# Four layers of attention and experts on eight cores: one graph of steps in place of one per phase, PSUM banks given out by the schedule, queries laid out by bf16 transposes

### Which function is being tuned?

```python
# x (4,256,128) f32, ctx (4,512,128) f32; 16 heads of 8
x = x + L0_xattn(ln(x), ctx, mask)        # keys and values from ctx
x = x + L0_ffn(ln(x), ...)                # 8 experts of 512, top 2, gelu, biases
x = x + L1_xattn(ctx, ln(x), ...)         # causal stairs for the first 128 queries
x = x + L1_ffn(ln(x), ...)                # 8 gated experts of 352, top 2
x = x + L2_xattn(ln(x), ctx, masks, ...)  # masked by key and by a 256x512 table
x = x + L2_ffn(ln(x), ...)                # 8 gated experts of 256, sparse mixer
x = x + L3_xattn(ln(x), ctx, ctx, ...)
x = x + L3_ffn(ln(x), ...)                # conv of 3, self-attention, ln, 8 experts of 512, all weighed, ln

def attention(q, k, v):                   # each of them, per head
    s = einsum('bqhd,bkhd->bhqk', q, k) / sqrt(8)
    return einsum('bhqk,bkhd->bqhd', softmax(s), v)
```

### Which lines change?

The phases go. `plan()` adds every step of the program (loads and stores too) to one graph with an estimate of its time, and `Steps.order()` runs through it once: of the steps that can begin, the one that begins first and, of those, the one with the longest way to the end, corrected by a table of offsets (`LEAD`), comes next on its engine. Each step that writes PSUM asks for one or two banks when it is placed and gets those that came free first; the step that empties them gives them back. Waits follow from the graph: a step waits for the steps it needs and for those that emptied its banks.

Beside that: the projection of the queries gives rows (queries on the partitions, weights put in the order of heads on the chip), the three bf16 parts are written side by side into HQ with strided broadcasts, and four bf16 transposes for each eight heads lay them out, in place of twelve matmuls with tables. The maxima go the same way, for eight heads at a time (two turns for a tile, before four), and one copy of ScalarE takes them over, before one of ScalarE and one of VectorE. Sums, their copy and their division are for eight heads at a time too. The first attention's keys go by store and load as those of the others; the self-attention's keys are turned as the queries are. The expert weights have 10 slots, before 8, and each load waits for the one two before it to have landed. Of the warming matmuls only 24 of 128 columns at the start are left.

```diff
-GROUP = 4
-NG = HEADS // GROUP
-WARM = [0, 2, 2, 2, 2, 2, 0, 2, 4]
+BANKS, BANK = 8, 512
+SLOTS = 10
+LEAD = {
+        "c_kept": 9.4, "divide": 43.0, ("down", 0, 1): -1.6, ("down", 1, 0): -3.8, ("down", 1, 1): -11.1, ("down", 3, 0): -9.1,
+        ("exps", 1, 1): -33.0, "forward_turn": 5.0, "gates": -16.6, "mask_row": -20.4, ("maxima", 2, 1): 5.1, "maxima": -24.9,
...
+}
+class Steps:
...
+    def order(self):
...
+        while ready:
+            best = None
+            for step in ready:
+                e = ENGINE[step[0]]
+                begin = max([free[e]] + [ended[x] if x in self.behind[step] or e == "pe" and ENGINE[x[0]] == "pe" else known[x] for x in self.after[step]])
+                n = sum(k for _, k in self.takes[step])
+                if n:
+                    when = self.room(self.takes[step], bank_free, held)[0]
+                    if when is None:
+                        continue
+                    begin = max(begin, when)
+                want = way[step] + LEAD.get((step[0], *step[1:3]), LEAD.get(step[0], 0.0))
+                if best is None or (begin, -want) < best[:2]:
+                    best = begin, -want, step
...
+            for tenant, mine in self.room(self.takes[step], bank_free, held)[1].items():
+                for b in mine:
+                    held[b] = tenant
...
+            if self.empties[step]:
+                for b in places[self.empties[step]]:
+                    del held[b]
+                    bank_free[b], emptied_by[b] = known[step], step
-                for part, name in enumerate(("q_hi", "q_mid", "q_lo")):
-                    pe.wait_ge(*s[name].at(t + 1))
-                    for j in range(NP // 2):
-                        ins = pe.matmul(query_bank(a, t)[:, j * P:(j + 1) * P], PLACE_Q[:, NP // 2 * g + j, part, :],
-                                        QPARTS[:, part, t * P:(t + 1) * P], start=(part == 0 and j == 0),
-                                        stop=(part == 2), skip_group_check=True)
+            def turn_rows(kind, a, t, g):
+                for j in range(4):
+                    ins = pe.transpose(bank(kind, a, t, g, dt=BF16)[:, tile(j)],
+                                       HQ[:, t, 8 * g + 2 * j:8 * g + 2 * j + 2, :].rearrange("q m c -> q (m c)"), IDB[:, :])
...
-                for j in range(GROUP // 2):
-                    for m in range(2):
-                        ins = pe.transpose(bank(7).bitcast(BF16)[head_rows(m, SPECIAL), j * P:(j + 1) * P],
-                                           HL[:, t, GROUP // 2 * g + j, m, :], IDB[:, :], tile_position=(0, HALF * m))
...
-            def warm(t, i):
-                for _ in range(2):
-                    pe.matmul(bank(1), IDB[:, :], SPECIALS[:, :], start=True, stop=True)
+            def warm():
+                for _ in range(24):
+                    pe.matmul(bank("warm")[:, 0:P], IDB[:, :], IDB[:, :], start=True, stop=True)
+            def room(*tenant):
+                for step in emptied[tenant]:
+                    pe.wait_ge(*done(*step))
+            for kind, *where in order["pe"]:
+                do[kind](*where)
```

More of the change, by code:

```diff
@@ L44 @@
 VW = 9 * HEADS + 24
+BANKS, BANK = 8, 512
 HALF = P // 2
[L46 to L70, removed]
-WARM = [0, 2, 2, 2, 2, 2, 0, 2, 4]
+BLOCKS = 6
+SPECIAL = 112
+MASKED, ALL = SPECIAL + 1, SPECIAL + 5
+QUARTER = 96
+Q_MID, Q_LO, Q_HI = (0, 2), (2, 3), (3, 6)
+K_HI, K_MID, K_LO = (1, 4), (0, 4), (5, 6)
 COLS = {}
@@ L132 @@
[L132 to L204, removed]
@@ new lines, with chunks_of, one_up, units_of @@
+SLOTS = 10
+ATTENTIONS = [(0, 0), (0, 1), (1, 0), (1, 1), (2, 0), (2, 1), (3, 0), (3, 1), (4, 0)]
+FORWARDS = [(0, 0), (0, 1), (1, 0), (1, 1), (2, 0), (2, 1), (3, 0)]
+BIASED_Q = (1, 3, 4)
+BIASED = 3
+PIECES = {0: 6, 1: 6, 2: 6, 3: 2}
+AFTER_POW = {0: 4, 1: 4, 2: 4, 3: 1}
+def chunks_of(l):
+    n = -(-HID[l] // P)
+    return [(e, c, min(P, HID[l] - P * c)) for e in range(NE) for c in range(n)]
+def one_up(l):
+    return l in (0, 3)
+def units_of(l):
+    return len(chunks_of(l)) // 2
+def unit(l, n):
+    return list(enumerate(chunks_of(l)[2 * n:2 * n + 2]))
@@ new lines, in last_chunk, with unit_of, number, numbered @@
+def last_chunk(l):
+    return -(-HID[l] // P) - 1
+def unit_of(l, e, c):
+    return (e * (last_chunk(l) + 1) + c) // 2
+def number(l, t, n):
+    return sum(units_of(x) for x, y in FORWARDS[:FORWARDS.index((l, t))]) + n
+def numbered(v):
+    for l, t in FORWARDS:
+        if v < units_of(l):
+            return l, t, v
+        v -= units_of(l)
+def key_tiles(a, t):
+    if a == 1 and t == 0:
+        places, x = [], 0
+        for k in range(KT):
+            places.append((x, 32 * k))
+            x += P - 32 * k
+        return places, x
+    n = KT if a < 4 else NT
+    return [(P * k, 0) for k in range(n)], P * n
@@ new lines, in keys_in, with before @@
+def keys_in(a):
+    return SK if a < 4 else SQ
+def before(a, t):
+    i = ATTENTIONS.index((a, t))
+    return ATTENTIONS[i - 1] if i else None
+ON = {
+    "pe": "warm keys values turn project query_rows scores shift_rows scores_t sums rows cols out forward_turn route up down "
+          "gates_turn gates_bias conv_turn conv own_keys own_key_rows own_values own_back",
+    "act": "act_load loaded kept high placed_a shifted exps summed c_kept forward_kept act gates_kept k_high k_mid v_kept table "
+           "padded convolved own_k_high own_k_copied_a own_v_kept",
+    "dve": "wide_d root_scale stats scale rest mid low placed_v maxima recip divide added scaled inputs gates h weigh second k_rest k_masked "
+           "k_low mask_row specials spread own_part own own_k_rest own_k_mid own_k_low own_k_copied_v own_rows left left_own affine done",
+    "pool": "zeros identity identity_b wide root parts biased exponentials forward_bias ones numbers fixed stairs unseen own_bias left_bias "
+            "border natural",
+    "sp": "load expert k_store k_place k_special k_mask k_no_mask store",
+}
@@ new lines, with __init__, handle, ends @@
+class Signals:
+    def __init__(self, nc, order):
+        self.nc, self.handles, self.count = nc, {}, {}
+        given = {}
+        for steps in order.values():
+            for step in steps:
+                given[step[0]] = self.count[step] = given.get(step[0], 0) + 1
+    def handle(self, *name):
+        if name not in self.handles:
+            self.handles[name] = self.nc.alloc_semaphore("_".join(map(str, name)))
+        return self.handles[name]
+    def ends(self, kind):
+        return self.handle(kind), 1
+    def done(self, *step):
+        return self.handle(step[0]), self.count[step]
+    def loaded(self, name):
+        return self.handle("load", name), 16
+    def weights(self, l, e):
+        i = NE * l + e
+        return self.handle("expert", i % SLOTS), 16 * (i // SLOTS + 1)
+    def stored(self, a, part):
+        return self.handle("k_store", a, part), 16
+    def keys_placed(self, a):
+        return self.handle("k_place", a), 16 * 8
+    def special(self, b):
+        return self.handle("k_special", b), 32
@@ L214, in go @@
         self.n += 1
-        ins.then_inc(*self.sem.plus(1))
+        ins.then_inc(self.sem, 1)
     def wait(self, but):
-        self.eng.wait_ge(*self.sem.at(self.n - but))
+        self.eng.wait_ge(self.sem, self.n - but)
     def __call__(self, ins):
@@ L226, in build @@
 def build(nc, d, out):
-    ctx = ExitStack()
-    with ctx:
+    order, places, emptied, _, _ = plan().order()
+    signals = Signals(nc, order)
+    done, ends, loaded = signals.done, signals.ends, signals.loaded
+    with ExitStack() as ctx:
         def sb(name, shape, dt=F32):
@@ L300, in build, with bank, two_banks, col @@
         XF = sb("XF", [P, P])
[L302 to L309, removed]
+        PS = ctx.enter_context(nc.psum_tensor("PS", [P, BANKS, BANK], F32))
+        k_parts = nc.dram_tensor("k_parts", [4, 3, P, SK], BF16).ap()
+        def bank(*tenant, dt=F32):
+            b, = places[tenant]
+            return PS[:, b, :] if dt == F32 else PS[:, b, :].bitcast(dt)
+        def two_banks(*tenant):
+            b, c = places[tenant]
+            return PS[:, b:c + 1, :]
+        def col(name, i=0, n=1):
             a = COLS[name][0] + i
-            return C[0:rows, a:a + n]
+            return C[:, a:a + n]
         def row(name):
@@ L315, in row @@
             return R[:, a:a + w]
[L317 to L331, removed]
@@ L497, in query_steps @@
-        def query_steps(steps, a, t, before=None):
-            add = steps.add
-            first = ("f", "n_scale", t)
-            if a:
-                add((a, "stats", t), ("f", "weigh", NE * (t + 1) - 1))
-                add((a, "root", t), (a, "stats", t))
-                add((a, "scale", t), (a, "root", t))
-                first = (a, "scale", t)
-            copies = "dve" if a else "act"
-            add((a, "turn", t), first, *([(*before, HEADS - 1)] if before else []))
```

(143 more changed lines are left out.)

2260 lines of the change are left out of this document (977 added, 1283 removed).

### What did one profiled run look like?

One profiled execution on the slowest core, in us unless ns is written; L12 is line 12 of the kernel. 1 busy time (PEld: TensorE's weight loads), 2 busy tenths in 40 slices (PEclk: granted clock), 3 DMA queues, 4 the chain that ended last, 5 costly groups with the idle time before them and its releaser, 6 DMA issues.

```text
span 365.3 us, 8750 instructions; the slowest of 8 cores (358.6 to 365.3 us)
## 1 busy us (share of the span) xinstructions
PE 315.0 (86%) x3364; PEld 230.8 (63%) x3364; DVE 225.3 (62%) x690; ACT 181.0 (50%) x364; POOL 73.3 (20%) x159
## 2 busy tenths in 40 slices
PE   6898949997799979998999979988998787779794
PEld 3334529864597829976797729856786454444494
DVE  5969756366946474586777464855995763353322
ACT  2465628783276523385327524464246373246273
POOL 9801025010351005010301015010401000010110
PEclk9699979999898979999999967999999999695799
DMA  7990001200077001200055000110075000000000
GB/s 186 321 275 11 4 1 54 72 8 2 1 237 257 2 2 44 75 14 2 2 171 177 2 2 29 62 43 2 0 231 233 2 3 2 0 0 2 0 3 7
DMA packets 11238, 23.18 MB, mean 63 GB/s; under 512 B 1773, under 2 KB 6718, under 8 KB 11070
## 3 DMA queue, kind: packets, MB, share of 16 engines
q1 hardware_dynamic: 10910, 22.50, 19.3%
q10 hardware_dynamic: 288, 0.13, 0.1%
HBM read 21.32 MB, written 1.25 MB: 62 GB/s over the span
## 4 chain that ended last, share of the span: by engine, by line
PE 63%; DVE 18%; issue 10%; ACT 7%; POOL 2%; POOLq 0%; DVEq 0%; ACTq 0%
PE PS L1606 14%; PE PS L1620 8%; PE PS L722 8%; PE PS L697 6%; DVE NM L859 6%; PE PS L648 4%; ACT PT L809 3%; PE PS L627 3%; DVE SEEN L856 2%; PE PS L349 2%; PE PS L1149 2%; PE PS L692 2%; PE PS L738 1%; PE PS L353 1%; DVE XN L335 1%
## 5 line engine op out<-in xcount | busy, mean ns | idle before, releaser
L809 ACT ACTIVATE PT<-PS 128x1024 f32<-128x1024 f32 (+1 forms) x64 | 60.8, 980 | 20.4 <-PE PS L697 17.3
L1620 PE MATMUL PS<-W,H 128*128 128x128 f32 (+1 forms) x352 | 60.4, 280 | 0.3 <-ACT H L1539 0.2
L648 PE MATMUL PS<-KOPS,QOP 128*128 128x512 bf16 x128 | 48.3, 396 | 11.5 <-DVE NM L859 5.5
L859 DVE TENSOR_REDUCE NM<-PS 128x1 f32<-128x512 f32 x80 | 52.4, 684 | 7.0 <-PE PS L648 6.3
L1606 PE MATMUL PS<-XNT,W 128*128 128x128 f32 (+1 forms) x384 | 53.3, 280 | 0.5 <-ACT XNT L1530 0.5
L1620 PEld LDWEIGHTS PS<-W,H 128*128 128x128 f32 (+1 forms) x352 | 50.6, 194 | 2.4 <-ACT H L1539 0.6
L1606 PEld LDWEIGHTS PS<-XNT,W 128*128 128x128 f32 (+1 forms) x384 | 48.6, 191 | 2.0 <-issue 1.5
L1539 ACT ACTIVATE H<-PS,C 128x128 f32<-128x128 f32 x96 | 34.5, 367 | 12.9 <-PE PS L1606 6.4
L331 POOL TENSOR_TENSOR RSTD<-VE,MINUS_HALF 128x1 f32<-128x1 f32 x20 | 11.1, 567 | 135.3 <-DVE VE L326 135.2
L697 PE MATMUL PS<-QOP,KOPS 128*128 128x128 bf16 (+3 forms) x512 | 36.4, 218 | 1.0 <-DVE QOP L865 0.5
L697 PEld LDWEIGHTS PS<-QOP,KOPS 128*128 128x128 bf16 x512 | 30.9, 98 | 9.2 <-issue 1.7
(11 more groups left out here) (222 smaller groups left out, 461.5 us busy)
## 6 DMA issues: line engine op xcount, KB each, us to landing
W<-in_we SPq DMA_DIRECT2D x16, 512.0 KB, 8.3
W<-in_we SPq DMA_DIRECT2D x8, 544.0 KB, 4.8
W<-in_we SPq DMA_DIRECT2D x8, 384.0 KB, 3.9
k_parts<-KPARTS SPq DMA_DIRECT2D x9, 128.0 KB, 1.7
KOPS<-k_parts SPq DMA_DIRECT2D x6, 192.0 KB
WA<-in_wattn SPq DMA_DIRECT2D x1, 1024.0 KB
KOPS<-k_parts SPq DMA_DIRECT2D x6, 128.0 KB
R<-in_rows SPq DMA_DIRECT2D x1, 648.0 KB
```

What stands on the lines that cost most here:

```text
L648: pe.matmul(bank(2 + i % 2), QOP[:, i // 2, t * P:(t + 1) * P], KOPS[:, a % 2, i, :], start=True, stop=True).then_inc(*s["scored"].plus(1))
L809: act.activation(filled(PT[:, u % 8, :]), filled(PS[u % 2 * 2][:, :]), ACT.Exp, scale=SCALE)\
L859: dve.tensor_reduce(m, x, AX.X, ALU.max).then_inc(*s["maxed"].plus(1))
L1620: pe.matmul(bank(4 + r % 2)[:, 0:P], H[0:z, u % 4, j, :], W[0:z, e, down0 + c * P:down0 + (c + 1) * P], start=(c == 0), stop=(c == nch - 1 ...
```

### What were the times without the change?

| | before |
|---|---|
| time, median of 3 | 368.59 us |
| the profiled execution: its time, its span | 367.04 us, 365.3 us |
| spans of the cores | 358.6 to 365.3 us |
| PE busy | 315.0 us (86%) x3364 |
| DVE busy | 225.3 us (62%) x690 |
| ACT busy | 181.0 us (50%) x364 |
| POOL busy | 73.3 us (20%) x159 |

### What did the forecast say?

TensorE was taken to bound the kernel where the change acts. Queries and maxima 11, first keys 4, warming 2, joints 11 and hand-overs 3 summed to 31 us, so 368.6 - 31 = 338 us, range 322 to 354.

### Faster or slower?

New time over old: 0.862, so faster.

The changed kernel takes 317.92 us (median of 10, 316.32 to 330.62) beside 368.48 us (median of 10) of the kernel before: a ratio of 0.862, 95% interval 0.859 to 0.865, or 50.6 us less. Each run's number in the experiments is a median, compared with 317.92 us. In some executions one die runs at a lower clock and the kernel takes longer: the medians take these in (without them each difference from 317.92 us changes by at most 0.6 us), and the rows of the experiment with the tiles in turn are from core 0, on the undisturbed die. The first four experiments stood beside 366.78 us for the kernel before (median of 7), 1.7 us less than here, so their differences from 317.92 us are sure to about 2 us.

The account below looks back on a forecast made before the run.

Parts of the forecast that it names:

- the term for the queries' layout: Placing queries and turning maxima on TensorE: lighter work saves 9 and 4.5 us, of which 11 of 13.5 us count.
- the terms for the order: Joints of phases and hand-overs: other tile's work and free PSUM banks save 11 us, fewer hand-overs 3 us.
- that for the first keys: Start of the kernel: the keys' placing (8.4 us) goes, a store and loads come instead, 4 us net gain.
- half of the joints, 11 us, and 3 us for fewer hand-overs: About five joints of phases, 22 us in all: half expected back; 3 us more from fewer hand-overs of eight heads.
- The forecast's 2 us for them: Warming matmuls on TensorE (9.1 us) go altogether; they ran while it had little else, so 2 us gained.
- The way to the other side: Without warming the clock falls more, about 17 us lost; empty joints and badly fitting order, another 20: 374 us.

Follow-up runs that it names:

- The first four experiments: Changed kernel with, in turn: the tiles' old order back (356.61 us), removed TensorE work repeated (326.07 us), old PSUM bank duties (339.56 us), offsets emptied (348.28 us).

### Why was the prediction wrong in size?

The forecast was faster by 31 us; the kernel got faster by 50.6 us (368.5 to 317.9). The direction and the term for the queries' layout held, the terms for the order were much too small, and that for the first keys had the wrong sign.

**The main cause, and the step that failed: "half of the joints, 11 us, and 3 us for fewer hand-overs".** The forecast saw stretches of 10 us between phases in which TensorE had 20 to 28 matmuls and a clock of 0.66 to 0.68, counted about five of them (22 us in all), and took half back. It didn't ask why they were there. ScalarE took the tiles in turn: tile 0's experts, tile 1's exponentials, tile 1's experts, tile 0's next exponentials, with a table load at every turn, and each time the next phase needed the end of the one attention that was just ending. The changed kernel does both tiles' exponentials and then both tiles' experts, so one tile's work covers the other tile's tail. With that order put back, in the same graph with the same free banks and transposes and with offsets found anew for it, the kernel took 356.6 us: 38.7 us of the 50.6 are lost again, and all the other changes together bring only 10 us. ScalarE's wait for the experts' input was 23.4 us before, 5.6 us after, and 19.6 us with the old order put back; TensorE's idle time rose from 48.8 to 71.3 us. Six fewer table loads are a part of it: six more, with the order kept, took 326.1 us, so about 8 us; the other 30 us or so are the order, together with whatever its offsets fit worse than those of the changed kernel, which no run separates.

The order is not all that shortened the middle. The second and the third layer got 36.9 us shorter (156.9 to 120.0, by the second tile of rows): TensorE's idle time there fell from 13.0 to 3.1 us and its clock rose from 0.94 to 1.00, but 18.7 us of its work had also left them (warming 6.2, keys and values made earlier 6.7, lighter layout 5.8). With the old order put back they took 126.6 us by that tile, and 30 us were lost before it, where the second tile's first attention waited for the first tile's experts.

**What the order needs.** With the PSUM banks' fixed duties put back the kernel took 339.6 us (21.6 us more), and with the table of offsets (`LEAD`) emptied 348.3 us (30.4 us more). The forecast had the free banks only as a part of its 11 us, and nothing for the offsets in its sum; its 3 us for fewer hand-overs no run measured alone. These losses and the 38.7 us overlap: they add up to more than the whole gain. So the order of the tiles is the largest single loss, but it pays in full only with free banks and fitted offsets, and without its table loads it is no larger than the offsets.

**The queries' and maxima's layout: 11 us forecast, about 8 us measured.** Issuing the queries' transposes three times, as many as the matmuls before, and the maxima's twice (216 more, 14.5 us of busy time) cost 8.2 us. The four turns for eight heads took 0.39 us where twelve matmuls had taken 0.83 us. This term was nearly right, and small.

**The first keys' placing: 4 us gained forecast, a loss in its place.** Store and load took longer than the 12.1 us of matmuls that they replaced (8.4 and 3.7 us in two groups). The keys are stored in three parts; the third part's store landed at 23.0 us, 8.3 us after its issue, the first scores began at 27.4 us (23.0 before) and the first exponentials at 41.0 us, 9.9 us later than before. TensorE idled 25.7 of the first 50 us, before 10.6 us. The transfers of the keys are one part of it: issued 3.1 us earlier in a run with a reordered start, the store landed at the same time, behind the placing of the first part. The other part is steps in fixed order that wait for late loads of masks and weights: moved behind tile 0's work they let the first exponentials come 5.6 us earlier, but tile 1 met them in its place and the time stayed at 317.3 us. How much of the time each of the two costs isn't settled.

**The rest of TensorE's work.** Nearly the whole of the difference of the spans (50.7 us) is in TensorE's busy time (315.0 to 265.8 us), which would tempt one to call the lighter work the cause. It isn't the main one: with the old order of the tiles and all of the lighter work the kernel still took 356.6 us. Two things make the numbers look so. Its idle time, 50.3 and 48.8 us, only seems unchanged: it grew by 15 us in the first 50 us and fell by 17 us behind them. And 12.7 us of the busy time were warming matmuls (14.9 to 2.2 us) which ran where TensorE had little else; without them the clock did not fall in the middle, where TensorE now idled for 3.1 of 120 us. The forecast's 2 us for them wasn't tested by a run. The keys and values of the last two layers, too, only moved, from the full middle into the start's holes: 6.7 us that the middle no longer has.

**The way to the other side** that the forecast named, a clock that falls more without warming, didn't come: the mean clock was 1.00 from 108.5 to 228.5 us, against 0.93 to 0.95 in the same layers before. It did fall at the start, to 0.81 over 50 us from 0.93, where TensorE waited for the keys, and a little behind the third layer, to 0.86 from 0.88.

### What carries over to other kernels?

When two tiles go through phases that use different engines or tables, look at the order in which the busiest shared resource alternates between phases before counting the idle time at the joints: one tile's tail is covered only if the other tile has work of the same phase left. The price is then not the joints' idle time but what the alternation costs in all: here 38.7 us, about 8 us of it table loads, where the joints' idle time and lost clock had been put at 22. Much of it is paid where the second tile first has to wait for the first one, and not at the joints. A fixed order of steps is only as good as the fit to the chip: emptying its offsets cost 30.4 us. What wasn't tried is to give loads behind a busy queue their measured time to landing in place of the unloaded one; moving the steps that wait for late loads behind the first tile's work only moved the wait to the second.

### What did the runs show of the hardware that was not expected?

- The same store of 128 KB to HBM landed after 1.7 us in one place and after 8.3 us (11.2 us with the start reordered) behind two loads of 192 KB in rows of 1 KB; a mask of 128 KB landed 13.1 us after its issue while the experts' weights were under way.
- A table load of ScalarE took 1.28 us and the next one could follow after 1.50 us with a one-element activation between them.
- A bf16 transpose of 128x128 costs about 0.07 us in a row of eight or more (14.5 us of busy time for 216), and 8.2 us of that reached the end of a kernel in which TensorE is busy for 84% of the span.
